# Summing rows of equal tokens over a whole expert group, so that three scatters go out together

**Profiler page.** The page is one execution under the profiler, slowest core; times in us unless marked ns, Lnnn a source line. Parts: engine busy times, 40 slices in busy tenths (PEclk is TensorE's granted clock), DMA queues, the critical chain, the costliest instruction groups (busy, mean ns, idle before and its releaser), DMA issues. The chain is left out here.

```text
span 3127.7 us, 72866 instructions
## 1 busy us (share of the span) xinstructions
PE 2741.0 (88%) x24374; PEld 1829.6 (58%) x24374; DVE 2304.0 (74%) x6090; ACT 1826.1 (58%) x3759; POOL 1589.8 (51%) x1867
## 2 busy tenths in 40 slices
PE   7989998999599999999788999899987479998774
PEld 4777886777233333333377788677765235555652
DVE  5998775888488888888388877689874387775741
ACT  3777664555156666666477766455552257875521
POOL 1222323876446666665322232487655556562555
PEclk9999998999689999999899999999987579998875
DMA  4000000000233333322200000000054556653532
GB/s 113 1 0 1 0 1 1 1 0 0 74 83 82 72 76 82 83 74 52 69 1 0 1 1 1 1 1 0 0 145 94 136 154 146 146 143 74 146 92 31
DMA packets 164592, 170.04 MB, mean 54 GB/s; under 512 B 42145, under 2 KB 142369, under 8 KB 163361
## 3 DMA queue, kind: packets, MB, share of 16 engines
q1 hardware_dynamic: 154880, 158.50, 20.1%
q0 software_dynamic: 9216, 7.87, 1.9%
q10 hardware_dynamic: 288, 1.05, 0.1%
HBM read 87.43 MB, written 78.86 MB: 53 GB/s over the span
## 5 line engine op out<-in xcount | busy, mean ns | idle before, releaser
L1984 DVE CUSTOM_DVE_ANT_0 la_ps<-la_ps,la_tri 128x512 f32<-128x512 f32 (+3 forms) x1024 | 481.8, 514 | 99.1 <-PE la_ps L1509 91.0
L1786 ACT ACTIVATE la_prob<-la_ps 128x512 f32<-128x512 f32 x640 | 373.9, 602 | 249.2 <-PE la_ps L1520 242.3
L489 POOL TENSOR_TENSOR f2l_prob<-f2l_prob,f2l_rec 128x512 f32<-128x512 f32 x128 | 133.0, 1060 | 330.8 <-DVE f2l_rec L686 330.8
L489 POOL TENSOR_TENSOR f1l_prob<-f1l_prob,f1l_rec 128x512 f32<-128x512 f32 x128 | 133.1, 1060 | 326.7 <-DVE f1l_rec L686 326.7
L1509 PE MATMUL la_ps<-la_ks,la_qs 48*128 48x512 bf16 (+3 forms) x1024 | 259.3, 321 | 44.9 <-DVE la_mx L1984 29.0
L1376 POOL TENSOR_SCALAR_AFFINE_SELECT la_prob<-la_prob 128x512 f32<-128x512 f32 x256 | 159.3, 634 | 219.0 <-ACT la_prob L1786 218.7
L1520 PE MATMUL la_ps<-la_qs,la_ks 50*128 50x512 bf16 (+3 forms) x1024 | 244.4, 310 | 5.0 <-ACT la_prob L1786 2.0
L1982 DVE TENSOR_REDUCE ca_mx<-ca_ps 128x4 f32<-128x512 f32 x256 | 174.2, 687 | 84.7 <-PE ca_ps L1509 83.8
L1520 PEld LDWEIGHTS la_ps<-la_qs,la_ks 50*128 50x128 bf16 x1024 | 67.0, 94 | 235.2 <-ACT la_prob L1786 162.0
L1786 ACT ACTIVATE ca_prob<-ca_ps 128x512 f32<-128x512 f32 x256 | 152.1, 602 | 89.6 <-PE ca_ps L1520 89.5
L1552 PE MATMUL la_ps_o<-la_prob,la_v 128*32 128x512 f32 (+3 forms) x2048 | 202.4, 470 | 0.0
(11 more groups left out here) (543 smaller groups left out, 7996.5 us busy)
## 6 DMA issues: line engine op xcount, KB each, us to landing
stack_image<-la_parts SPq DMA_DIRECT2D x192, 128.0 KB, 2.4
stack_image<-ca_parts SPq DMA_DIRECT2D x192, 128.0 KB, 2.4
la_qs<-stack_image SPq DMA_DIRECT2D x64, 192.0 KB, 3.5
la_ks<-stack_image SPq DMA_DIRECT2D x64, 192.0 KB, 4.4
ca_qs<-stack_image SPq DMA_DIRECT2D x64, 192.0 KB, 3.5
ca_ks<-stack_image SPq DMA_DIRECT2D x64, 192.0 KB, 4.4
x_odd_chunks<-f2l_zero SPq DMA_DIRECT2D x5, 832.0 KB
gather_table<-fw_wqkv SPq DMA_DIRECT2D x16, 256.0 KB, 2.3
```

The costliest lines, as they stand in the source:

```text
L489: nc.gpsimd.tensor_tensor(pr[:, g], pr[:, g], rc[:, g].rearrange("p (h o) -> p h o", o=1).broadcast_to([P, PAIRS, P]), ALU.mult).then_inc( ...
L1786: nc.scalar.activation(prob[q % 2][:, n], ps2[n % 2][:], ACT.Exp, scale=SM).then_inc(S["p_sb"], 1)
L1984: last = nc.vector.tensor_tensor_reduce(bank[:, col:col + width], bank[:, col:col + width], tri[:, T - width:T], 1.0, -BIG, ALU.add, ALU.m ...
```

**Old kernel.**

- time, median of 3 runs: 3121.19 us (3117.57 to 3141.45)
- the profiled execution: its own time: 3129.74 us
- its span in the trace: 3127.7 us
- PE busy: 2741.0 us (88%)
- DVE busy: 2304.0 us (74%)
- ACT busy: 1826.1 us (58%)
- POOL busy: 1589.8 us (51%)
- mean granted TensorE clock: 0.908 of full speed

**Computes.**

```python
x_new = x + 0.5 * shared_ffn(norm(x))                      # dense part, all 8192 tokens
for e in range(64):                                        # expert part, 64 x 48 = 3072 slots
    for slot, t in enumerate(list_of(e)):                  # up to 48 token numbers
        y = gelu(norm(x)[t] @ w1[e]) @ w2[e]
        x_new[t] += 0.5 * weight[t, e] * y                 # a token can stand in several lists
```

**Modification.** Rows with equal tokens are now summed over the three chunks of a group. `same` holds, for chunk j of the group, its comparison with chunks j, j+1 and j+2 as far as they belong to the group (384, 256 and 128 columns). `combine` gives chunk `to` the sum over chunks 0 to `to`, so 6 products of 128 x 128 instead of 3. A row is sent to a spare row if its token stands earlier in its own chunk or anywhere in a later chunk of the group. A group then names each real row once, its three scatters go out one after the other without a wait between them, and only the next group waits for them. All scatters of m1 go to one tensor. There are 384 spare rows, one per row of a group. `x_odd_chunks`, its zeroing in f2 and its load and addition in ca are gone. PE's and ACT's orders are changed as well: the turn and the hidden layer of group g+1 stand before `combine(g)` and the copy to `yc`.

The diff, cut to its core:

```diff
-            if cleared is not None:
-                sp.wait_ge(zero_ready, 1)
-                rows = cleared.rearrange(RUNS, p=P)
-                for n in range(5):
-                    sp.dma_start(rows[:, 13 * n:13 * n + 13], zero[:].broadcast_to([P, 13, C])).then_inc(zero_stored, 16)
-                sp.wait_ge(zero_stored, 80)
...
         def load_part(eng, n):
-            for to, rows in zip((y, odd), source):
-                eng.dma_start(to[:, part(n)], rows.rearrange(RUNS, p=P)[:, part(n)]).then_inc(x_in[n], 16)
+            eng.dma_start(y[:, part(n)], source.rearrange(RUNS, p=P)[:, part(n)]).then_inc(x_in[n], 16)
...
             def part_tiles(n, tiles):
-                ts = slice(tiles[0], tiles[-1] + 1)
-                ch.step(nc.vector.tensor_tensor(y[:, ts], y[:, ts], odd[:, ts], ALU.add))
                 for j in tiles:
...
-PS = P
+PS = 3 * P
...
             sp.wait_ge(S["cleared"], 1)
-            sp.dma_start(xo[TOK:TOK + PS, :], zero[:]).then_inc(S["pad_stored"], 16)
+            for j in range(3):
+                sp.dma_start(xo[TOK + P * j:TOK + P * j + P, :], zero[:]).then_inc(S["pad_stored"], 16)
...
-            pool.wait_ge(S["pad_stored"], 16)
-            for c in range(NCH):
-                if c % 3 == 0:
-                    pool.wait_ge(S["sidx_ready"], c // 3 + 1)
-                    pool.wait_ge(S["c_sb"], c // 3 + 1)
-                if c >= SR:
-                    pool.wait_ge(scattered[c % SR], 16 * (c // SR))
-                nc.gpsimd.indirect_dma_start(out=sums[c % SR][:, :], ...)
-                for ahead in range(*reach(c)):
-                    gather(ahead)
+            pool.wait_ge(S["pad_stored"], 48)
+            for c in range(6, 9):
+                gather(c)
+            for g in range(G8):
+                pool.wait_ge(S["sidx_ready"], g + 1)
+                pool.wait_ge(S["c_sb"], g + 1)
+                if g:
+                    pool.wait_ge(scattered[(g - 1) % 2], 48 * ((g + 1) // 2))
+                for c in range(3 * g, 3 * g + 3):
+                    nc.gpsimd.indirect_dma_start(out=xo[:, :], ...).then_inc(scattered[g % 2], 16)
+                if g + 3 < G8:
+                    for c in range(3 * g + 9, 3 * g + 12):
+                        gather(c)
...
-                for j in range(3):
-                    last = nc.tensor.matmul(ps_o[g % 2][:, P * j:P * j + P], same[:, g % 2, j], ys[:, g % 2, j], start=True, stop=True)
+                for to in range(3):
+                    for j in range(to + 1):
+                        col = FIRST_COL[j] + P * (to - j)
+                        last = nc.tensor.matmul(ps_o[g % 2][:, P * to:P * to + P], same[:, g % 2, col:col + P], ys[:, g % 2, j],
+                                                start=j == 0, stop=j == to)
...
+            gather_turn(0)
+            expert_hidden(0)
             for g in range(G8):
-                gather_turn(g)
-                expert_hidden(g)
                 expert_out(g)
+                if g < G8 - 1:
+                    gather_turn(g + 1)
+                    expert_hidden(g + 1)
                 combine(g)
...
+            hidden_rows(0)
+            for g in range(G8):
+                if g < G8 - 1:
+                    hidden_rows(g + 1)
                 act.wait_ge(S["c_ps"], g + 1)
                 if g >= 2:
-                    for r in range(SR):
-                        act.wait_ge(scattered[r], 16 * uses(3 * (g - 1), SR, r))
+                    act.wait_ge(scattered[g % 2], 48 * (g // 2))
                 nc.scalar.copy(yc[:, g % 2], ...)
...
+            ch.step(nc.vector.memset(earlier, 0.0))
             dve.wait_ge(S["tb_in"], 16)
...
-                nc.vector.tensor_tensor(same[:, u], tb[:, ...], v[:, g]..., ALU.is_equal).then_inc(S["same_ready"], 1)
+                for j in range(3):
+                    last = nc.vector.tensor_tensor(same[:, u, FIRST_COL[j]:FIRST_COL[j] + WIDTH[j]], tb[:, 3 * P * g + P * j:3 * P * g + 3 * P],
+                                                   v[:, g, j:j + 1].broadcast_to([P, WIDTH[j]]), ALU.is_equal)
+                last.then_inc(S["same_ready"], 1)
                 dve.wait_ge(S["same_ready"], g + 1)
-                ch.step(nc.vector.tensor_tensor(earlier[:], same[:, u], later[:].broadcast_to([P, 3, P]), ALU.mult))
-                ch.step(nc.vector.tensor_reduce(dup[:, g], earlier[:], X_AX, ALU.max))
+                for j in range(3):
+                    last = nc.vector.tensor_tensor(earlier[:, j, 0:WIDTH[j]], same[:, u, FIRST_COL[j]:FIRST_COL[j] + WIDTH[j]],
+                                                   later[:, 0:WIDTH[j]], ALU.mult)
+                ch.step(last)
+                ch.step(nc.vector.tensor_reduce(dup[:, g], earlier, X_AX, ALU.max))
```

More of the change, by code:

```diff
@@ L341, in load_expert_constants, with light_attention @@
     eng.dma_start(c["own"][:], w["own"]).then_inc(sem, 16)
[L342 to L346 removed]
+    eng.dma_start(c["later"][:], w["later"]).then_inc(sem, 16)
+    eng.dma_start(c["spare"][:], w["spare"].rearrange("p (a j) -> p a j", a=1)).then_inc(sem, 16)
+def light_attention(nc, tag, x, y, scale_a, shift_b, s_rows, smax, na, logk, posw, wparts, lw, hw, w, ident, weff=None, consts=None):
     SM = DH ** -0.5
@@ L1934, in _ @@
             else:
[L1935 removed]
+                dve.wait_ge(x_in[0], 16)
                 nc.vector.nop(nofuse=True)
@@ L2110, with moe_block @@
 BIG = 1e30
-def moe_block(nc, tag, runs, x, scale_a, shift_b, turned, w, table, lists, xo, ident, stats, c, free=None, second=None):
+def moe_block(nc, tag, runs, x, scale_a, shift_b, turned, w, table, lists, xo, ident, stats, c, free=None):
     XR, OR, GR = 3, 3, 3
@@ L2160, in moe_block @@
         away = A.sb("away", [P, G8, 3])
-        same = A.sb("same", [P, 2, 3, P])
-        earlier = A.sb("earlier", [P, 3, P])
+        unused = pick[:].rearrange("p n e -> p (n e)")
+        same = unused[:, 0:12 * P].rearrange("p (u k) -> p u k", u=2)
+        earlier = unused[:, 12 * P:21 * P].rearrange("p (j k) -> p j k", j=3)
+        FIRST_COL, WIDTH = (0, 3 * P, 5 * P), (3 * P, 2 * P, P)
         dup = A.sb("dup", [P, G8, 3])
@@ L2190, in moe_block @@
         gathered = [A.sem(f"gathered{u}") for u in range(GR)]
[L2191 to L2199, removed]
+        scattered = [A.sem(f"scattered{u}") for u in range(2)]
         uses = lambda n, ring, u: len(range(u, n, ring))
@@ L2309, in _ @@
                 pool.wait_ge(ob_stored[u], 16 * uses(B, OR, u))
-            pool.wait_ge(S["pad_stored"], 16)
-            for c in range(NCH):
-                if c % 3 == 0:
-                    pool.wait_ge(S["sidx_ready"], c // 3 + 1)
-                    pool.wait_ge(S["c_sb"], c // 3 + 1)
-                if c >= SR:
-                    pool.wait_ge(scattered[c % SR], 16 * (c // SR))
[L2317 to L2320, removed]
-                for ahead in range(*reach(c)):
-                    gather(ahead)
-            for u in range(SR):
-                pool.wait_ge(scattered[u], 16 * uses(NCH, SR, u))
+            pool.wait_ge(S["pad_stored"], 48)
[7 more added lines that the diff above has]
+                for c in range(3 * g, 3 * g + 3):
+                    nc.gpsimd.indirect_dma_start(out=xo[:, :], out_offset=bass.IndirectOffsetOnAxis(ap=sidx[:, c:c + 1], axis=0),
+                                                 in_=yc[:, g % 2, c % 3, :], in_offset=None, compute_op=ALU.add,
+                                                 bounds_check=TOK + PS - 1, oob_is_err=True)\
+                        .then_inc(scattered[g % 2], 16)
+                if g + 3 < G8:
+                    for c in range(3 * g + 9, 3 * g + 12):
+                        gather(c)
+            for u in range(2):
+                pool.wait_ge(scattered[u], 48 * (G8 // 2))
         @block.tensor
@@ L2470, in _, with hidden_rows @@
                     nc.scalar.mul(ob[(k - 1) % OR][:], ps_o[(k - 1) % 2][:].rearrange("p (n c) -> p n c", n=TPB), 0.5).then_inc(S["ob_ready"], 1)
-            for g in range(G8):
+            def hidden_rows(g):
                 act.wait_ge(S["xs_ps"], g + 1)
@@ L2570, in _, with routed_ffn @@
                                         ALU.mult).then_inc(S["y_sb"], 1)
-def routed_ffn(nc, tag, x, y, a, b, logk, w, ident, iota, stats, lw, dots=None, source=None, extra=(), weff=None, consts=None, cleared=None):
+def routed_ffn(nc, tag, x, y, a, b, logk, w, ident, iota, stats, lw, dots=None, source=None, extra=(), weff=None, consts=None):
     with ExitStack() as ctx:
@@ L2610, in macaron_block @@
             back=A.sb("back", [E, 8]), mod8=A.sb("mod8", [E, 8]), div8=A.sb("div8", [E, 8]), own=A.sb("own", [P, 3, 8]),
-            later=A.sb("later", [P, 1, P]), spare=A.sb("spare", [P, 1]))
+            later=A.sb("later", [P, 3 * P]), spare=A.sb("spare", [P, 1, 3]))
         y = A.sb("y", [P, NT, C])
```

26 lines of the change are left out of this document (8 added, 18 removed).

**Predicted.** It took m1 as bound by POOL's issuing, m2 by scatter landings, and DVE as the bound in part of ca. -24.7 + 2.8 - 8.3 + 0.6 = -29.6 us from 3121.19 gave 3091.6 us, range 3081 to 3107 for 8 in 10.

**Effect.** Change in run time: -1.0%.

| | before | after |
|---|---|---|
| median of 4 runs each | 3129.23 us (3117.57 to 3141.45) | 3097.78 us (3091.03 to 3102.59) |
| profiled execution, span | 3127.7 us | 3097.8 us |

The ratio is 0.9900, 95% interval 0.9871 to 0.9929. Another 9 executions of the changed kernel (median 3098.62) against 14 of the one before (3125.06) gave 0.9923, 0.9893 to 0.9953. The gain is real, 0.8 to 1.0%; a median of 3091.6 was forecast from a base of 3121.19, which with more executions became 3125 to 3129.

A forecast was written before the change was run, and what follows sets the result against it.

The forecast's parts named there:

- forecast (1): Whole kernel: the forecast itself, with PE at its lower clock, 3091.6 us, own range 3085 to 3098; chance 0.50.
- Period of a group: Expert parts: POOL issues three scatters and three gathers per group, 3 x 1.89 + 3 x 1.30 = 9.57 us.
- First to last scatter: Each expert part: 67.3 us by POOL's pace plus 0.7 for the loop over two groups, hence 68.0 us.
- First scatter +3.4 us: Each expert part: combine(0) behind group 1's turn and hidden layer makes the first scatter 3.4 us later.
- Landing of a scatter: Expert parts: with three scatters in flight to one tensor, a landing still takes 3.3 us.
- m2 -24.7, m1 +2.8: Expert parts: 3.4 + 68.0 us against 96.2 in m2 (-24.7) and against 68.6 in m1 (+2.8).
- Start of ca -2.8: Start of ca: without the odd half's later landing and its addition, the first statistics come 2.8 us earlier.
- Maxima -5.5: ca, first score matmul to second batch: 27.2 us become 21.7 without DVE's additions, -5.5 us (bounds 0 and -6.7).
- (2): Expert parts and ca: PE's clock rises early, -34 us in all, 3087 us; chance 0.20.
- (3): Expert parts: gathers land 1 to 2 us later or POOL is held up, +7 to +14, 3099 to 3106; chance 0.17.
- (4): ca: nothing gained beyond the first 2.8 us, another DMA wait replacing the additions, 3097 us; chance 0.10.
- (5): Loop over two groups: slower than before; landings of 7.8 us eat the gain, at 10 us 3137; chance 0.03.

**Why the prediction was right.**

The time, 3097.78 us, lies in the range and within 1% of before, the likeliest of the three cases; forecast (1) gave 3085 to 3098 as its own. The difference forecast, -29.6 us, meets -31.4 between the medians and -29.9 between the profiled spans. That the sum is met so closely is in part luck: in this pair ca gave 6.1 us and not 8.3, and the 1.9 us ahead of f2, which nobody forecast and no line of the change explains, stood in for the rest. Forecast (1) also assumed PE at its lower clock. In the expert parts that was not so (mean 0.70 and 0.77 after, 0.50 before), but it changed little, as POOL sets the period. By its steps:

- **Period of a group, 9.57 us.** Measured 9.52 to 9.75 in the five groups with gathers. Right.
- **First to last scatter, 68.0 us.** Measured 68.3 and 68.8, and in the experiments with after's waits, old order aside, 67.9 to 69.3. Right. The loop over two groups cost 9.00 - 7.85 = 1.15 us in m2 and 8.78 - 7.85 = 0.93 in m1, where 0.7 were taken. That waits are what went is shown by putting them back.
- **First scatter +3.4 us.** Measured +2.96 in each part. The term that was over-sized is `combine`: twice made 3.30, twelve matmuls in a row took 2.93.
- **Landing of a scatter, 3.3 us.** Right in the median, though the earlier trace rows gave it from 12 scatters and not from 48. Landings over 3.6 us, named as a sign of being wrong, came four times in 48, up to 4.9, and held nothing up that the timelines show.
- **m2 -24.7, m1 +2.8.** Measured -24.5 and +2.6, so an over-sized start and an under-sized loop nearly cancel.
- **Start of ca -2.8.** Measured -2.6 (15.6 to 13.0 us). The kernel that only loads shows 1.8 of it as the loads (14.8); the one that adds too has 15.7.
- **Maxima -5.5.** This term was sized too high. From the first score matmul to the second batch 23.5 us, against 27.2 before and 21.7 forecast: -3.7 in this pair. Up to the first copy of maxima the loads and additions are worth 5.7 us (73.8 - 68.1), start included; the clock is 0.50 there in every execution, but for 3 to 10 us in nine of the eleven. With the 1.2 us estimated for the additions behind that copy it makes 6.9 us, not 8.3. In the middle of ca both kernels take 22.1 us for two copies, so the change gives nothing there, as taken. The end of ca differed by 3 more, and there the clock was at 0.50 for 33.9 us before and 23.7 after. The mean of seven executions with after's ca is 433.7 us against 443.3 of two of before: -9.6. So -8.3 is near to the stretch as a whole, but some 6.9 us is what the change removes by its work. That it also brings a better clock, which could make up the rest, is not shown by two executions of before.
- **Zeroing in f2, 0.** Measured 740.8 to 741.0 us with and without it, 743.5 once without. Right.
- **Spare rows +0.6.** They take 1.30 us for three at the start of m2. m2's first gather starts 0.4 us later after the mark, but `expert_out(0)` 110.8 us after it in both. So 0 was their price.
- **Outside the sum, -1.9 us** ahead of f2, in code that is the same; that stretch took 1532.4 to 1536.5 us over all kernels but the one with the sum first.

Of the rivals, (2), PE's clock, came in part: in m2 it was at 0.69 to 0.93 in the windows shown, and freed little: POOL sets the period, and the loop still cost 1.15 us. (3), later gathers and a held-up POOL, did not come: gathers +0.2 us in the median, and of the 48 scatters six kept POOL busy for 1.65 to 1.79 us instead of 1.54 to 1.63. DVE's work on `same` and `earlier` lies beside POOL's in each group. At 0.37 us per group this would have made +2.6 us per part; by m2's 68.8 against 67.3 it is worth at most 1.5 us, of which 1.15 are the loop. The Trainium skill (SBUF — State Buffer, Who interferes with whom) says that a DVE instruction with two SBUF inputs contends with a GpSimd instruction that reads SBUF. The trace shows no more of that than those six. (4) is excluded by the two kernels that load: the additions alone are worth 3.9 us up to the first copy. (5) needed landings of 7.8 us; the longest gather took 4.7.

**What to carry to other kernels.**

When a wait for a landing is taken away, look what it hid: gathers inside waits were free, the same gathers in a row are the new period, and it is the issuing engine that sets it. So count instructions by their distance from start to start (1.9 and 1.3 us here), and check the loop of the engines behind it at the lower clock as well. A reordering that hides latency in the steady state is paid once per part at its start. Here the start cost 1.7 us of it, and the steady state gave back 2.4 in one part and -1.0 in the other, so it has to be weighed with both. And where stretches differ by several us between executions of the same code, find a mark up to which they agree before a term is read from them, and compare what lies behind it only at the same clock.

**What the runs showed of the hardware.**

- Three scatter-adds in flight to one tensor land 3.3 us after their start in the median (3.2 to 4.9, 48 scatters), as two to two tensors did (3.2 to 3.4, 12 scatters). No serialising beyond POOL's 1.9 us between starts was seen.
- Two executions of the same instructions in ca got PE's upper clock in the windows at 76 and at 88 us from the same mark, and needed 20.0 and 24.0 us from the first to the third copy; the one in which PE had been busier got it later.
- The same expert parts ran at another clock of PE after the change, which altered order and products on it: through the scatters of m1 and m2 it was 0.50 in both executions of before, and 0.70 to 0.77 in the mean in both of after.
- Between executions of the same kernel the stretch from the third copy in ca to m2 took 348.6 and 343.6 us (before), 345.6 and 341.7 us (after), with PE's clock at 0.50 for 33.9 and 12.9, 23.7 and 13.4 us of it.
